# Self attention by strips in fours with undivided probabilities, and cross attention's context behind the last scores

### Which function is being tuned?

```python
# self attention of layer 0 (B=4, T=256, 16 heads of 8)
scores = einsum('bhqd,bhkd->bhqk', Q, K) / sqrt(8)
scores = scores + sigmoid(et_gate) * time_bias[idx] + is_gate
attn = softmax(scores, axis=-1)
context = matmul(attn, V)                       # (1, 4, 16, 256, 8)
context = context.transpose(0, 2, 1, 3, 4).reshape(4, 256, 128)
x = layernorm(x + context @ Wo.T + bo)
# cross attention of layer 0
scores = einsum('bhnd,bhmd->bhnm', qh * scale, kh) + attn_bias + attention_mask
ctx = einsum('bhnm,bhmd->bhnd', softmax(scores), vh)
x = layernorm(x + ctx @ Wo + bo)
```

### Which lines change?

The scores of the four batches of one head are computed by four matmuls that each use one strip of 32 rows, into four banks; only four masked copies of the queries are needed, one by DVE and three by POOL. The probabilities are no longer divided: a second set of matmuls, with ones in the place of the values, gives the sums, and one reciprocal and one product for four pairs divide the contexts. ACT's exponential writes no sum. The copies out of PSUM are shared out between DVE and ACT. The order of the steps is written anew up to the cross attention; its context (`x0_context`) comes behind the last scores, in a bank of the scores. The third transfer waits for the second, the fourth for four exponentials, the fifth and sixth for the normalised second row tile. The number of idle matmuls at the start and at some places is changed. In one group of matmuls of the feed-forward block the order of two terms is turned round.

```diff
 
 
-LATE = {"fourth": 4, "fifth": 8, "sixth": H}
-
-
-def attention(kind, items, mask_ahead):
-
-
-    rounds = []
-    for i in range(-1, items + 3):
-        r = []
-        if 0 <= i + mask_ahead < items and i + mask_ahead >= FIRST_MASKS:
-            r.append(("mask", kind, i + mask_ahead))
-        if i + 1 < items:
-            r.append(("scores", kind, i + 1))
-        if 0 <= i < items:
-            r.append(("exps", kind, i))
-        if 0 <= i - 1 < items:
-            r.append(("finish", kind, i - 1))
-        if 0 <= i - 2 < items:
-            r.append(("turn", kind, i - 2))
-        if i >= 3 and (i - 3) % G4 == G4 - 1:
-            r.append(("values", kind, (i - 3) // G4))
-        if r:
-            rounds.append(r)
-    return rounds
+
+LATE = ("fourth", "fifth", "sixth")
+
+
+
+
+
+def a0_cycle(g):
+
+    h = G4 * (g + 1)
+    steps = [("a0_block", h - 4), ("a0_block", h - 3), ("a0_copy", h - 4), ("a0_copy", h - 3), ("a0_four", g + 1)]
+    if g > 0:
+        steps.append(("a0_output", g - 1))
+    steps += [("a0_block", h - 2), ("a0_block", h - 1)]
+    steps += [(name, h + n) for n in range(G4 - 1) for name in ("a0_least", "a0_exp")]
+    steps += [("a0_least", h + G4 - 1), ("a0_copy", h - 2), ("a0_copy", h - 1)]
+    if g > 0:
+        steps.append(("a0_taken", g - 1))
+    return steps + [("a0_exp", h + G4 - 1)]
...
 MIDDLE = """
-scores a0 9, exps a0 8, scores a0 10, turn a0 6, finish a0 7, mask a0 12, exps a0 9, finish a0 8, turn a0 7,
-mask a0 13, scores a0 11, finish a0 9, turn a0 8, exps a0 10, scores a0 12, values a0 1, mask a0 14, exps a0 11,
-turn a0 9, finish a0 10, exps a0 12, mask a0 15, a0_out 0, scores a0 13, finish a0 11, add a0 0, turn a0 10,
-scores a0 14, var a0 0, exps a0 13, finish a0 12, turn a0 11, scores a0 15, finish a0 13, exps a0 14, exps a0 15,
-turn a0 12, normed a0 0, values a0 2, x0_turn 0, turn a0 13, finish a0 14, finish a0 15, x0_turned 0, turn a0 14,
-turn a0 15, values a0 3, x0_query 0, a0_out 1, x0_queried 0, add a0 1, x0_scores 0 0, var a0 1, x0_biased 0 0,
-normed a0 1, x0_scores 0 1, x0_turn 1, x0_less 0 0, x0_turned 1, x0_biased 0 1, x0_query 1, x0_exp 0 0, x0_queried 1,
-x0_less 0 1, x0_probs 0 0, x0_scores 1 0, x0_biased 1 0, x0_placed 0 0, x0_exp 0 1, x0_scores 1 1, x0_less 1 0,
-x0_probs 0 1, x0_biased 1 1, x0_values 0 0, x0_placed 0 1, x0_exp 1 0, x0_values 0 1, x0_heads 0, x0_less 1 1,
+a0_block 12, a0_block 13, a0_copy 12, a0_copy 13, a0_out 0, add a0 0, var a0 0, x0_context, a0_output 2, a0_block 14,
+normed a0 0, a0_copy 14, x0_turn 0, x0_turned 0, a0_block 15, a0_taken 2, x0_query 0, a0_copy 15, x0_queried 0, x0_scores 0 0,
+x0_biased 0 0, x0_less 0 0, x0_exp 0 0, a0_output 3, a0_taken 3, x0_scores 0 1, a0_out 1, x0_biased 0 1, add a0 1,
+x0_probs 0 0, x0_placed 0 0, var a0 1, x0_less 0 1, normed a0 1, x0_exp 0 1, x0_turn 1, x0_turned 1, x0_query 1,
+x0_queried 1, x0_scores 1 0, x0_biased 1 0, x0_scores 1 1, x0_less 1 0, x0_probs 0 1, x0_biased 1 1,
+x0_values 0 0, x0_placed 0 1, x0_exp 1 0, x0_values 0 1, x0_heads 0, x0_less 1 1,
 x0_back 0, x0_backed 0, x0_out 0, x0_probs 1 0, x0_exp 1 1, add x0 0, var x0 0, normed x0 0, x0_placed 1 0,
 table Gelu, f0_turned 0, x0_probs 1 1, f0_turn 0, lambda, d1_masks, x0_values 1 0, f0_logits 0, f0_up 0 0, f0_choose 0,
 f0_hidden 0 0, f0_up 0 1, f0_hidden 0 1, x0_placed 1 1, f0_tanh 0, f0_up 0 2, x1_context, x0_values 1 1, x0_heads 1,
...
 def order():
     yield ("a0_project",)
-    yield from first_masks("a0")
     yield ("a0_bias",)
-    rounds = [step for r in attention("a0", H, FIRST_MASKS) for step in r]
-    rounds.insert(rounds.index(("turn", "a0", 1)) + 1, ("a0_values",))
-    rounds.insert(rounds.index(("turn", "a0", 3)) + 1, ("x0_context",))
-    yield from rounds[:rounds.index(("scores", "a0", 9))]
+    yield ("a0_four", 0)
+    yield ("a0_values",)
+    for s in range(G4):
+        yield ("a0_least", s)
+        yield ("a0_exp", s)
+    yield ("a0_valued",)
+    for g in range(G4 - 1):
+        yield from a0_cycle(g)
...
 SCORES, TURNS, OUTS, REST = (0, 1, 2), (3, 4), (5,), (6, 7)
+A0_SCORES, A0_TURNS, A0_REST, X0_KV = (0, 1, 2, 7), (3, 4, 6), (6,), (0,)
...
 
-BUSY = {("x0_turn", 0): 2, ("x0_turn", 1): 4, ("x0_query", 0): 2, ("x0_query", 1): 3, ("x0_back", 0): 5, ("x0_out", 0): 2,
...
 
-EARLY = 16
+EARLY = 10
+
+LATER = 4
...
         a0_vals = sb("a0_vals", [P, QT, H, 2 * PADV + HD])
+        a0_ones = sb("a0_ones", [P, 2 * PADV + HD])
+        a0_r = sb("a0_r", [P, 2, US * AS])
         a0_heads = sb("a0_heads", [P, QT, US, 2, AS])
...
         def _(sp):
             for p in PACKS:
-                if p in LATE:
-                    sp.wait_ge(exp_new, LATE[p])
+                if p == "third":
+                    sp.wait_ge(arrived["second"], N_IN)
+                if p == LATE[0]:
+                    sp.wait_ge(exp_new, G4)
+                elif p in LATE:
+                    sp.wait_ge(x_new, X_NEW[("a0", 1)])
                 sp.dma_start(packs[p][:, :], I[p]).then_inc(arrived[p], 16)
...
             def a0_values():
-                i = banks.take(pe, "a0_v", REST)
+                i = banks.take(pe, "a0_v", A0_REST)
+                for _ in range(LATER):
+                    mm(PS[:, i, 0:P], plain[:, :], plain[:, :])
                 for kt in range(QT):
                     for b in range(B):
                         o = (kt * B + b) * STRIP
                         last = mm(PS[:, i, o:o + STRIP], xT[:, b, kt * P:(kt + 1) * P], V["a0_wv"])
                 last.then_inc(banks.full[i], 1)
 
...
-            def scores(kind, s):
-                if s == 0:
+            def a0_four(g):
+                if g == 0:
                     banks.await_read(pe, "a0_k")
-                if masked_by_pool(kind, s):
-                    pe.wait_ge(masked_p, MASKED_P[(kind, s)])
+                    pe.wait_ge(masked, 1)
                 else:
-                    pe.wait_ge(masked, MASKED[(kind, s)])
-                i = banks.take(pe, ("a", kind, s), SCORES)
+                    pe.wait_ge(masked_p, g)
+                places = []
                 for tt in range(QT):
-                    last = mm(PS[:, i, tt * T:(tt + 1) * T], QB[:, s, tt * P:(tt + 1) * P], k_all[:, 0, :])
-                last.then_inc(banks.full[i], 1)
-
-            def turn(kind, s):
+                    for b in range(B):
+                        if tt == 0:
+                            places.append(banks.take(pe, ("a0_s", G4 * g + b), A0_SCORES))
+                        rows = slice(STRIP * b, STRIP * (b + 1))
+                        last = mm(PS[:, places[b], tt * T:(tt + 1) * T], QB[rows, g, tt * P:(tt + 1) * P],
+                                  k_all[rows, 0, :])
+                        if tt == QT - 1:
+                            last.then_inc(banks.full[places[b]], 1)
+
+            def a0_block(s):
+                i = banks.take(pe, ("a0_t", s), A0_TURNS)
                 pe.wait_ge(arrived["second"], N_IN)
-                pe.wait_ge(probs_new, s + 1)
-                i = banks.take(pe, ("t", kind, s), TURNS)
+                stay_busy(i, "a0_block", s)
+                pe.wait_ge(exp_new, s + 1)
                 for kt in range(QT):
                     for qt in range(QT):
                         last = pe.transpose(PS[:, i, kt * T + qt * P:kt * T + (qt + 1) * P],
                                             probs(s, qt)[:, kt * P:(kt + 1) * P], ident)
                 last.then_inc(banks.full[i], 1)
 
-            def values(kind, g):
+            def a0_output(g):
                 for j in range(G4):
-                    banks.await_read(pe, ("t", kind, G4 * g + j))
+                    banks.await_read(pe, ("a0_t", G4 * g + j))
+                pe.wait_ge(zeroed, 1)
                 banks.await_read(pe, "a0_v")
-                i = banks.take(pe, ("o", kind, g), OUTS)
+                i = banks.take(pe, ("a0_y", g), OUTS)
                 n = US * AS
-                for r in range(RS):
-                    for kt in range(QT):
-                        for j in range(G4):
-                            s = G4 * g + j
-                            last = mm(PS[STRIP * j:STRIP * (j + 1), i, 0:n],
-                                      a0_vals[:, kt, s, PADV - HD * r:PADV - HD * r + STRIP],
-                                      PT[:, s % RING, kt * T + r * n:kt * T + (r + 1) * n],
-                                      r == 0 and kt == 0, r == RS - 1 and kt == QT - 1)
+                for o, vals in ((n, None), (0, a0_vals)):
+                    for r in range(RS):
+                        places = slice(PADV - HD * r, PADV - HD * r + STRIP)
+                        for kt in reversed(range(QT)):
+                            for j in range(G4):
+                                s = G4 * g + j
+                                last = mm(PS[STRIP * j:STRIP * (j + 1), i, o:o + n],
+                                          a0_ones[:, places] if vals is None else vals[:, kt, s, places],
```

(136 more changed lines are left out.)

### Where does the old version spend its time?

How to read it: one execution, slowest core, us unless ns; L and a number is a source line. 1 busy time by engine, 2 the same in 40 slices (tenths; PEclk the granted TensorE clock), 3 DMA queues, 4 the chain that set the end, 5 groups by cost and what they waited for, 6 DMA issues and landing times.

```text
span 189.7 us, 4407 instructions; the slowest of 8 cores (187.6 to 189.7 us)
## 1 busy us (share of the span) xinstructions
PE 169.2 (89%) x1656; PEld 126.4 (67%) x1656; DVE 116.3 (61%) x371; ACT 84.2 (44%) x205; POOL 46.6 (25%) x68
## 2 busy tenths in 40 slices
PE   7869997987979989899799999999988999779991
PEld 7758876866658989799655533442577466468991
DVE  0188999880578357756268975941235688642853
ACT  2146678874043872231400646467501575632320
POOL 8268195100110101249394000000004000014001
PEclk9999999997999999999999999999999999999998
DMA  5800857008950000000000000000000000000000
GB/s 139 260 17 0 253 198 232 0 3 268 312 183 0 5 0 0 0 3 3 0 5 0 0 0 3 2 0 3 2 0 0 3 0 3 0 3 0 2 0 14
DMA packets 1284, 9.11 MB, mean 48 GB/s; under 512 B 240, under 2 KB 496, under 8 KB 752
## 3 DMA queue, kind: packets, MB, share of 16 engines
q1 hardware_dynamic: 1264, 8.84, 14.7%
HBM read 8.77 MB, written 0.07 MB: 47 GB/s over the span
## 4 chain that ended last, share of the span: by engine, by line
PE 55%; DVE 12%; issue 11%; POOL 8%; ACT 7%; DMA 5%; SPq 0%; POOLq 0%; DVEq 0%; ACTq 0%
PE PS L543 44%; DMA of_third<-in_third 5%; PE PS L595 4%; POOL QB L1105 2%; DVE least L1241 2%; PE PS L845 2%; POOL QB L1110 2%; DVE QB L1363 1%; DVE acc L1414 1%; PE PS L757 1%; PE PS L556 1%; PE PS L779 1%; ACT PT L921 1%; DVE x_mx L1366 1%; ACT PR L935 1%
## 5 line engine op out<-in xcount | busy, mean ns | idle before, releaser
L543 PE MATMUL PS<-of_second 128*128 128x128 f32 x202 | 27.4, 283 | 2.2 <-DVEq L1283 1.1
L543 PEld LDWEIGHTS PS<-of_second 128*128 128x128 f32 x202 | 24.7, 195 | 6.1 <-issue 2.5
L1262 DVE TENSOR_REDUCE d_top<-PS 128x2 f32<-128x512 f32 x32 | 20.1, 686 | 5.4 <-PE PS L543 4.8
L1116 POOL TENSOR_TENSOR rstd<-mv,neghalf 128x1 f32<-128x1 f32 x9 | 5.0, 555 | 73.9 <-DVE mv L1305 73.9
L935 ACT ACTIVATE PR<-PR,least 128x256 f32<-128x256 f32 x32 | 16.0, 501 | 8.8 <-DVE least L1227 8.5
L543 PE MATMUL PS<-QB,d_k 32*128 32x512 f32 x64 | 19.4, 631 | 0.3 <-DVE d_top L1262 0.3
L543 PE MATMUL PS<-QB,d_qs 32*128 32x512 f32 x64 | 19.3, 630 | 0.0
L543 PE MATMUL PS<-k_all,QB 128*128 128x256 f32 x64 | 16.4, 387 | 2.2 <-POOL QB L1096 1.4
L983 ACT ACTIVATE PR<-PS 128x512 f32<-128x512 f32 x16 | 9.1, 597 | 14.8 <-PE PS L543 14.5
L543 PEld LDWEIGHTS PS<-k_all,QB 128*128 128x128 f32 x64 | 11.1, 190 | 4.3 <-POOL QB L1096 1.8
L1236 DVE TENSOR_SCALAR PR<-PR,recip 128x256 f32<-128x256 f32 x32 | 13.4, 459 | 0.6
(11 more groups left out here) (211 smaller groups left out, 321.2 us busy)
## 6 DMA issues: line engine op xcount, KB each, us to landing
of_sixth<-in_sixth SPq DMA_DIRECT2D x1, 3456.0 KB, 13.7
of_fourth<-in_fourth SPq DMA_DIRECT2D x1, 2056.0 KB, 10.9
of_fifth<-in_fifth SPq DMA_DIRECT2D x1, 1057.0 KB, 6.2
of_third<-in_third SPq DMA_DIRECT2D x1, 1025.0 KB, 9.5
of_first<-in_first SPq DMA_DIRECT2D x1, 586.0 KB, 6.7
of_second<-in_second SPq DMA_DIRECT2D x1, 320.0 KB, 7.5
d_w<-in_fifth SPq DMA_DIRECT2D x16, 4.0 KB
out<-X SPq DMA_DIRECT2D x1, 64.0 KB, 1.6
```

The lines of the kernel that those rows point to most:

```text
L543: return pe.matmul(o, l, r, start=start, stop=stop, skip_group_check=True)
L1116: pool.tensor_tensor(rstd[:, q:q + 1], mv[:, q, 1:2], neghalf[:, :], ALU.pow).then_inc(rstd_new, 1)
L1262: dve.tensor_reduce(d1_top[:, g % 2, qt, :, at:at + 1].rearrange("p j w -> p (j w)"), PS[:, k, :].rearrange("p (j t) -> p j t", j=2), AX.X ...
```

### How long did it take before?

| What | us |
|---|---|
| median of 3 runs (191.98 to 192.29) | 192.08 |
| the profiled execution | 192.35 |
| its span on the slowest core (core 7; the others 187.6 to 189.5) | 189.7 |
| busy in the span: PE, DVE, ACT, POOL | 169.2, 116.3, 84.2, 46.6 |
| first score matmul of the self attention begins | 9.69 |
| last exponential of the self attention ends | 42.23 |
| last matmuls with values begin | 45.09 |
| projection of the second row tile begins | 48.42 |
| normalised second row tile written (begins) | 52.18 |

### Faster or slower?

The kernel after took 190.64, 188.87, 183.36 and 184.41 us in its four executions, a median of 186.64 against 192.19 before (191.98 to 192.54). The trace is that of the first execution; core 2 is its late core, and the other seven (179.7 to 180.8 us) can be read beside it.

The account below looks back on a forecast made before the run. The prediction took PE to remain the limit in the self attention. Gains of 6.5 (PE's path), 1.3 (first transfer) and 2 us (cross attention) sum to 9.8 us, giving 182.3 us, 178.5 to 186.5 in 8 of 10 cases.

Parts of the forecast that it names:

- first step: Self attention: three engines are about equally loaded, so relieving one brings nothing unless the others are relieved too.
- The step that failed: Self attention: PE's work falls from 31.4 to 25.5 us, PE remains the limit; path gain 5.9 us, perhaps 6.5.
- The start: Kernel start: with the third transfer held back, the first should land some 1.3 us earlier than its 6.7 us.
- The head start of the cross attention: Its first scores come ahead of the last values and second projection, so DVE's chain begins earlier: about 2 us.
- The way to the other side: Self attention: PE waits for last exponentials, clock halves, its 25.5 us nearly double, kernel near 200 us; chance of slower 0.04.

### Why was the prediction partly right?

The prediction said 182.3 us (178.5 to 186.5) and faster. The kernel became faster, by 4.3% (interval 3.8 to 4.9), about 183.9 us when no core is late, inside the range; with the late cores of two executions the median of all four is 186.64 us, just above it.

**The main cause.** Before, PE and DVE were both nearly full in the self attention: from the first scores to the last exponential, 32.5 us on core 0, PE was busy 29.1 us and DVE 28.9. The change relieves both. Scores by strips take PE 4.6 us in place of 16.4, the missing divisions save DVE 13.3 us, and the same stretch took 21.4 us, with PE busy 19.6 and DVE 17.6. That both must be relieved together is shown: from a version with 16 idle matmuls at the start, which took 185.11 us, putting the division back, and with it ACT's sums and copies, brought 195.34 us (1.0113 of the kernel before, 1.0065 to 1.0161; a lower clock of PE explains about 2 of these 10 us, an estimate from a granted clock of 0.94 over 31.7 us), and lengthening the score matmuls from 4.6 to 13.2 us brought 193.92 us (1.0024, 0.9995 to 1.0052). Neither half alone gives anything. The prediction's first step said so of three engines "about equally loaded"; ACT was busy 23.1 of the 32.5 us and waited for DVE, and its relief was not tested by itself.

**The step that failed.** "PE remains the limit, and the gain on the path is its 5.9 us, perhaps 6.5." That PE remains the limit holds: from the first scores to the second projection (the output projection of the second row tile) it is busy 29.7 of 33.1 us after, DVE 25.9, ACT 18.1. The size failed: that stretch became 4.3 us shorter (37.3 to 33.1), not 6.5. PE's attention work fell by more than forecast, 7.8 us on one core (30.6 to 22.8). But the new list gives PE other work in the same stretch, which the prediction put at nothing: the cross attention's first scores, moved ahead of the projection, are 2.2 us, and idle matmuls about 2 us more than before. So PE's busy time there fell by 2.4 us only (32.2 to 29.7) and its waiting by 1.8 (5.2 to 3.3). The moved scores were entered as a gain of 2 us and never as a cost. With these scores put behind the last values the second projection did not come earlier, since a wait for DVE and an unexplained pause of 1.8 to 2.4 us took their place; so what they cost on the path is read from PE's busy time and not shown by a run.

**The start: right size by luck, wrong cause.** The prediction gave 1.3 us to the first transfer, which was to land sooner when the third is held back. The first scores came 1.5 us earlier (7.58 us on core 0, 9.12 before), but because the idle matmuls at the start were cut from 16 to 10: with 16 again, and the third transfer still held back, they began at 9.06 us on the median core, 9.16 before the change. With 16 and the third transfer released the first matmuls with data began at 6.36 to 7.47 us, against 6.34 to 7.69 with it held back. Before the change the first data had landed on every core before those idle matmuls ended (7.44 against 7.77 us on core 7).

**The head start of the cross attention** was forecast at 2 us. On core 0 the stretch behind the second projection shrank by 1.8 us, as it must when work moves ahead of the projection; the price of that stands ahead of it. With the old order put back the median core was 2.1 us longer, so the new order pays; but a pause of 1.8 to 2.4 us fell into PE's last values there on all eight cores, which the new order does not have. Without it the two orders would lie within about 0.3 us (an estimate, 2.1 less the pause). So the 2 us are not shown to come from the head start.

**The way to the other side** was PE waiting for the last exponentials in the four-pair cycles, its clock at half through the attention, and 200 us. A half clock came, by another way: one core of the traced execution ran its matmuls at half speed until 20 us and ended at 188.9 us, beside 179.7 to 180.8 on the others. With 10 idle matmuls PE ended them at 5.69 us there, with its clock not yet risen, and then waited 0.92 us for data. Of the other cores four had no pause, three of them with idle matmuls as slow (4.56 to 4.64 us, 4.64 on the late core); three had a pause, of 0.23 to 1.06 us, behind idle matmuls that had sped up (3.89 to 4.45 us). All seven ran their first scores at full speed, 1.15 us. With 16 idle matmuls no core was late in four executions (185.11 us); with 4 every core paused 1.4 to 2.9 us, began at half speed, and the kernel took 190.94 us. The late core of the second execution left no trace; that it had the same cause is likely and not shown. The way that the prediction described did show up with the division put back: PE waited 11.4 us at the turns, and the granted clock was 0.50 on a core from 16 to 20 us.

The Trainium skill ("TensorE: Matmul & The Clock Gate", Part 1) says that the number of matmuls that run slow at the start differs from run to run of one kernel. The traces show such a spread between cores and between runs: the 20 idle matmul instructions took 3.89 us on core 0 and 4.64 on core 2 of one execution, and the late core was core 2 in the first and core 5 in the second.

### What carries over to other kernels?

Where several engines are nearly full in a stage, price them together. Then take two fixed points of the busiest engine's in-order list and write down all that it does between them before and after: also idle matmuls, and work of the next block that is moved ahead. Here 7.8 us less of attention work became 4.3 us on the path. The time is that of the slowest core, so a warm-up that is cut to what most cores need puts the time in the hands of the one core that needs more; 16 idle matmuls cost 2 us on the median core, and a core that starts at half speed was 8 us late.

### What did the runs show of the hardware?

The row of the granted clock did not show the slow start. These are the stretches of core 2 after (PE, PEld, DVE, ACT, POOL busy, granted clock, DMA share, GB/s):

```profile
10.00:15.00 5.00, 5.00 (x30) 4.28 (x27) 2.84 (x16) 2.82 (x8) 5.00 (x7) 1.00 0.31 125
15.00:20.00 5.00, 5.00 (x31) 4.06 (x31) 1.18 (x3) 1.07 (x3) 0.76 (x4) 1.00 0.49 158
```

It says 1.00 while the same 16 score instructions took 2.09 us in place of 1.15. With the division put back they took 2.09 us as well, on core 1 at 16.67 us, and there the row says 0.50. So it was the lower level (1.2 and not 2.4 GHz), and at the start of these kernels the durations of equal instructions tell it, not this row. The rows also show that PE was busy for the whole of these 10 us and stayed at the lower level until 20 us.

A pause of PE without a releaser ("issue") fell into the values of the third group of four pairs on all eight cores after, 0.66 us on core 0 and 1.21 on core 2, and one of 1.81 to 2.36 us into the last values when the cross attention's first half was put behind them. The kernel before has such pauses too, 0.86 and 0.34 us at turns. The instruction queue's packets rose from 13 to 16. That PE ran ahead of its instructions there would explain it, but no run tested it.

DVE's normalisation of the first tile took 2.02 us on core 0, where the same instruction took 0.35 us for the second tile:

```profile
31.61 2.02 DVE L1307 TENSOR_SCALAR X<-y,mv,rstd 128x128 f32<-128x128 f32 x1
31.65 1.90 POOL L1094 TENSOR_TENSOR x_kb<-x_k,of_first 128x1024 f32<-128x1024 f32 x1
```

POOL's product ran over the same time. The Trainium skill ("SBUF — State Buffer", section "SBUF: two separate sides") says that the two engines share a pair of ports, which for some instructions of DVE one engine holds for a whole instruction while the other waits, and that the first to start gets it. The two rows fit a wait of DVE, which ends 0.08 us behind POOL; but its row begins 0.04 us before POOL's, so the order does not follow from them, and no run took POOL's product away. PE had other work in that stretch, so no effect on the end is shown.
